# A gated block of windowed attention and routed experts: the attention product in fp32, its output projected three tiles late, the routing of the first half spread over tiles

**Profiler page.** One profiled execution on the slowest core, in us unless ns is written; L12 is line 12 of the kernel. 1 busy time (PEld: TensorE's weight loads), 2 busy tenths in 40 slices (PEclk: granted clock), 3 DMA queues, 4 the chain that ended last, 5 costly groups with the idle time before them and its releaser, 6 DMA issues.

```text
span 323.9 us, 6605 instructions
## 1 busy us (share of the span) xinstructions
PE 209.6 (65%) x2231; PEld 144.1 (44%) x2231; DVE 225.0 (69%) x559; ACT 186.4 (58%) x349; POOL 134.3 (41%) x151
## 2 busy tenths in 40 slices
PE   0447847788769653963610018999999999999300
PEld 0324535455547433841510003666666666666200
DVE  1888766979898998397874004777777777777336
ACT  1245728698889854542110004788888888888321
POOL 8870000624664443006767760243434343434411
PEclk9997989697997975555555556999999999999955
DMA  5664767173272230001113112111111111100084
GB/s 141 158 184 137 216 141 242 25 205 102 96 131 88 99 97 1 2 1 43 49 41 112 60 42 64 43 50 43 51 51 45 45 51 51 38 23 27 1 263 126
DMA packets 39152, 27.43 MB, mean 85 GB/s; under 512 B 16700, under 2 KB 36032, under 8 KB 39120
## 3 DMA queue, kind: packets, MB, share of 16 engines
q1 hardware_dynamic: 33792, 16.42, 19.2%
q0 software_dynamic: 4192, 10.51, 9.9%
q10 hardware_dynamic: 1136, 0.08, 0.2%
HBM read 17.07 MB, written 10.38 MB: 85 GB/s over the span
## 4 chain that ended last, share of the span: by engine, by line
PE 32%; DVE 31%; ACT 15%; issue 9%; DMA 6%; POOL 5%; SPq 1%; ACTq 0%; POOLq 0%; DVEq 0%
PE bank L703 25%; POOL routed L506 5%; DVE QE L1209 4%; DVE QE L1199 4%; ACT QE L666 4%; PE bank L914 4%; ACT QE L662 4%; ACT P L632 3%; DMA VB<-expert_out 2%; DVE MX L1100 2%; DVE X L982 2%; DMA X<-in_x_dram 2%; ACT PH L634 2%; DVE C L1217 1%; DVE PL L1136 1%
## 5 line engine op out<-in xcount | busy, mean ns | idle before, releaser
L519 POOL DMA_INDIRECT expert_out<-QE,XG x39 | 40.7, 1044 | 74.0 <-DVE QE L1205 71.1
L703 PE MATMUL bank<-WE,XGT 128*128 x234 | 59.3, 391 | 1.0 <-DVE XGT L1190 0.9
L670 ACT ACTIVATE QE<-bank 128x512 f16<-128x512 f16 x78 | 45.8, 588 | 6.3 <-PE bank L914 6.2
L662 ACT ACTIVATE QE<-bank 128x512 f32<-128x512 f32 x39 | 23.3, 597 | 38.5 <-PE bank L703 36.9
L506 POOL DMA_INDIRECT routed<-QKX,pos x32 | 31.4, 980 | 29.3 <-DVE pos L1085 20.2
L1136 DVE TENSOR_TENSOR PL<-P,PH 128x512 f16<-128x512 f32 x32 | 28.8, 911 | 11.4 <-ACT PH L634 10.9
L1199 DVE TENSOR_TENSOR QE<-QE,bank 128x512 f32<-128x512 f32 x39 | 26.8, 688 | 8.8 <-ACT QE L662 8.6
L1209 DVE TENSOR_TENSOR QE<-QE 128x512 f16<-128x512 f32 x39 | 27.0, 692 | 8.5 <-ACT QE L666 7.3
L703 PE MATMUL bank<-WE,QE 128*128 x312 | 32.1, 246 | 0.8 <-DVE QE L1205 0.8
L703 PEld LDWEIGHTS bank<-WE,XGT 128*128 128x128 f16 x234 | 21.8, 100 | 21.5 <-issue 3.5
L1190 DVE COPY XGT<-bank 128x256 f16<-128x256 f16 x39 | 11.4, 291 | 27.1 <-PE bank L884 27.1
(11 more groups left out here) (166 smaller groups left out, 453.1 us busy)
## 6 DMA issues: line engine op xcount, KB each, us to landing
parts<-QKX SPq DMA_DIRECT2D x28, 128.0 KB, 2.6
XG<-routed SPq DMA_DIRECT2D x39, 64.5 KB, 1.8
WS<-in_L_ffn_Wg_dram POOLq DMA_DIRECT2D x8, 256.0 KB, 2.9
WS<-in_L_ffn_Wu_dram POOLq DMA_DIRECT2D x8, 256.0 KB, 3.1
WS<-in_L_ffn_Wd_dram POOLq DMA_DIRECT2D x8, 256.0 KB, 4.4
KS<-parts SPq DMA_DIRECT2D x4, 512.0 KB
VB<-expert_out SPq DMA_DIRECT2D x4, 512.0 KB, 5.7
QE<-parts SPq DMA_DIRECT2D x16, 96.0 KB
```

What stands on the lines that cost most here:

```text
L519: pool.indirect_dma_start(out=expert_out[:, :], out_offset=bass.IndirectOffsetOnAxis(ap=XG[:, u, 2 * D:XW].bitcast(I32), axis=0), in_=YS[: ...
L662: act.activation(SG[:, s % 2, :], bank[s % 2][:, :], ACT.Silu).then_inc(s_silu, 1)
L670: return act.activation(HT[:, p, k, :], bank[4 + p][:, :].bitcast(F16)[:, H * k:H * k + H], ACT.Copy)
L703: return pe.matmul(o, a, b, start=start, stop=stop, skip_group_check=True)
```

**Old kernel.**

| | us |
|---|---|
| median of 3 runs | 327.85 (325.75 to 328.73) |
| the profiled execution, its own time | 325.72 |
| its span | 323.9 |
| busy in the span: TensorE, its weight loads | 209.6, 144.1 |
| VectorE, ScalarE, GpSimd | 225.0, 186.4, 134.3 |
| first maxima of the attention start | 43.03 |
| normalising (L1109) of every second tile starts, middle of the attention | 85.12, 95.42, 105.73 |
| normalising of the last tile starts | 146.37 |
| first scatter of the second half of the tokens starts | 168.75 |
| DMA of the last scatter | 187.99 to 190.27 |

**Reference program.**

```python
def sliding_window_attn(q, k, v):            # 32 sequences of 64 tokens, 16 heads of 8; nb = 1 here
    qb = q.reshape(Bq, H, nb, 64, D)
    kc, vc = ctx(k), ctx(v)                  # the block before (here masked zeros) and the block itself
    scores = einsum('bhnrd,bhncd->bhnrc', qb, kc)
    scores = where(band & not_before_start, scores, -inf)
    return einsum('bhnrc,bhncd->bhnrd', softmax(scores), vc)
...
x = x + tanh(g_xattn) * (attn(layernorm(x) @ wq.T + bq, ctx @ wk.T + bk, ctx @ wv.T + bv) @ wo.T + bo)
n = layernorm(x)
gates, experts = softmax(top_k(n @ Wr + br, 2))          # 2 of 8 experts for each token
x = x + tanh(g_ffn) * sum(gate_e * (silu(n @ Wg[e]) * (n @ Wu[e])) @ Wd[e])
```

**Modification.**

- The exponential of a tile stays in fp32 (two buffers) and is multiplied with fp32 values in 16 matmuls of 64 rows by 18 columns; before there were 32 matmuls with fp16 pairs, 36 and 18 columns wide. The copies to fp16, the subtraction, the copy of the values and the sum over halves are gone, with their semaphores.
- The turning and projection of the attention's output (O, OT) run three tiles behind the scores instead of two, in the other bank, and O has four buffers.
- ScalarE and GpSimd split half an expert in every tile instead of a whole one in every second tile.
- The routing work of the first eight tiles is done one step a tile: scale of the norm at tile 10, norms at 11 and 12, fp16 rows for the experts at 13 and 14, choice of experts at 15; the count and the places come after the last tile. Before, these steps stood in tiles 12 to 15, and the rows of the second quarter came after the attention.

The core of the diff:

```diff
-        VB = sb("VB", [P, NT, HEADS, 36], F16)
-        VW = HEADS * 36
-        VR = sb("VR", [P, 4, VW], F16)
+        VB = sb("VB", [P, NT, HEADS, 18], F32)
         VBf = VB[:, :, :, :].rearrange("p t h w -> p (t h w)")
         MX = sb("MX", [P, 2, 8, 2], F32)
-        P32 = sb("P32", [P, 2, 512], F32)
-        PH = sb("PH", [P, 2, 1024], F16)
-        PL = sb("PL", [P, 2, 1024], F16)
-        SM = sb("SM", [P, 8, 18], F32)
+        P32 = sb("P32", [P, 2, 1024], F32)
...
-        O = sb("O", [P, 2, D], F32)
+        O = sb("O", [P, 4, D], F32)
...
+            def high_halves(e, k):
 
                 act.wait_ge(s_ws[e % 2], 48 * (e // 2 + 1))
-                act.activation(WE[:, e * EW:e * EW + 2 * H],
-                               WS[:, e % 2, 0:2, :].rearrange("p k n -> p (k n)"), ACT.Copy)
-                act.activation(down_half(e, 0),
-                               WS[:, e % 2, 2, :].rearrange("p (h n) -> p h n", h=HC), ACT.Copy).then_inc(s_wh[e % 2], 1)
-
-            def values(t):
-
...
             def follow(t):
+                if t >= LAG:
+                    output_out(t - LAG)
                 if t == NT - 2:
+                    normed_out(0)
+                if t == NT - 1:
                     normed_out(1)
+                if t >= 2:
+                    act.wait_ge(s_pv, t - 1)
                 for gp in (0, 1):
                     act.wait_ge(s_st[gp], t + 1)
-                    if t > 0:
-                        act.wait_ge(s_pl[gp], t)
-                    act.activation(P32[:, gp, :], bank[2 + gp][:, :], ACT.Exp).then_inc(s_exp[gp], 1)
-                    act.wait_ge(s_exp[gp], t + 1)
-                    act.activation(PH[:, t % 2, 512 * gp:512 * gp + 512], P32[:, gp, :], ACT.Copy).then_inc(s_ph[gp], 1)
-                    if gp == 0 and t >= 2:
-                        output_out(t - 2)
-                if t != NT - 1:
-                    act.wait_ge(s_mt, t + 2)
-                    shift(t + 1)
-                    values(t + 1)
-                if t % 2 and t != NT - 1:
-                    weights_high(t // 2)
-
-                if t == NT - 3:
-                    normed_out(0)
+                    act.activation(P32[:, t % 2, 512 * gp:512 * gp + 512], bank[2 + gp][:, :], ACT.Exp).then_inc(s_exp[gp], 1)
+                    if gp == 0 and t != NT - 1:
+                        act.wait_ge(s_mt, t + 2)
+                        shift(t + 1)
+                high_halves(t // 2, t % 2)
 
             attention(lead, follow)
 
-            output_out(NT - 2)
-            output_out(NT - 1)
-            weights_high(E - 1)
+            for t in range(NT - LAG, NT):
+                output_out(t)
...
             def turn_output(t):
-
+                pe.wait_ge(s_o, t + 1)
 
                 for b in (0, 1):
                     at = P + P * b
-                    tr = pe.transpose(bank[6][0:64, at:at + P], O[:, t % 2, 64 * b:64 * b + 64], ident[:, :])
+                    tr = pe.transpose(bank[6][0:64, at:at + P], O[:, t % 4, 64 * b:64 * b + 64], ident[:, :])
                 tr.then_inc(s_ot, 1)
 
             def project(t):
                 pe.wait_ge(s_otev, t + 1)
-                mm(bank[4 + t % 2][:, OCOL:OCOL + P], OT[:, t % 2, :], WO[:, :], True, True).then_inc(s_op, 1)
+                if t + 1 < NT:
+                    pe.wait_ge(s_o, t + 2)
+                if t >= 2:
+                    pe.wait_ge(s_x2, t - 1)
+                mm(bank[5 - t % 2][:, OCOL:OCOL + P], OT[:, t % 2, :], WO[:, :], True, True).then_inc(s_op, 1)
...
             def products(t):
 
 
-                pe.wait_ge(s_pl[1], t + 1)
+                pe.wait_ge(s_exp[1], t + 1)
                 if t >= 2:
-                    pe.wait_ge(s_x2, t - 1)
+                    pe.wait_ge(s_o, t - 1)
+                if t >= LAG:
+                    pe.wait_ge(s_x2, t - LAG + 1)
                 for g in range(4):
                     for r in range(4):
-                        r1, at = 64 * (r % 2), 36 * (2 * g + r // 2)
-                        col, at_v = 256 * g + 64 * r, 36 * (4 * g + r)
-                        mm(bank[4 + t % 2][r1:r1 + 64, at:at + 36], PH[:, t % 2, col:col + 64], VR[:, t % 4, at_v:at_v + 36],
-                           g == 0 and r < 2)
-                        pv = mm(bank[4 + t % 2][r1:r1 + 64, at:at + 18], PL[:, t % 2, col:col + 64], VR[:, t % 4, at_v:at_v + 18], False, True)
+                        r1, at, col = 64 * (r % 2), 18 * (2 * g + r // 2), 256 * g + 64 * r
+                        pv = mm(bank[4 + t % 2][r1:r1 + 64, at:at + 18], P32[:, t % 2, col:col + 64], VB[:, t, 4 * g + r, :],
+                                g == 0 and r < 2, True)
                 pv.then_inc(s_pv, 1)
 
             def follow(t):
                 q, at_q = t // 4, P * (t % 4)
                 pe.wait_ge(s_shift, t + 1)
-                if t == NT - 2:
-                    pe.wait_ge(s_max, NT)
-                if t < NT - 1:
-                    max_rows(t + 1)
-                if t == NT - 2:
-                    turn_normed(1)
+                if t >= LAG:
+                    turn_output(t - LAG)
                 if t == 0:
+                    pe.wait_ge(s_hi, 3 * NQ)
                     pe.wait_ge(s_lo, 3 * NQ)
                     pe.wait_ge(s_wperm, 2)
 
                     mm(bank[7][:, 0:P], bvb[:, :], WO[:, :], True, True).then_inc(s_bias, 1)
 
                 for gp in (0, 1):
-                    if gp == 1 and t >= 2:
-                        pe.wait_ge(s_o, t - 1)
+                    if t > 0:
+                        pe.wait_ge(s_exp[gp], t)
                     for g2 in (0, 1):
                         for rp in (0, 1):
                             at = 256 * g2 + 128 * rp
                             mm(bank[2 + gp][:, at:at + P], shift_w[:, 4 * rp + 2 * gp + g2, :],
                                shift_m[:, t % 2, :], g2 == 0 and rp == 0)
-                    if gp == 1 and t >= 2:
-                        turn_output(t - 2)
                     for g2 in (0, 1):
                         for b in (0, 1):
                             g, toks = 2 * gp + g2, slice(at_q + 64 * b, at_q + 64 * b + 64)
                             st = mm(bank[2 + gp][64 * b:64 * b + 64, 256 * g2:256 * g2 + 256],
                                     KS[:, q % 2, g, toks], QE[:, q % 2, g, 2 * (t % 4) + b, :, :].rearrange("p r q -> p (r q)"), False, True)
                     st.then_inc(s_st[gp], 1)
-                if t == NT - 1:
-                    count(0)
+                    if gp == 0 and t < NT - 1:
+                        pe.wait_ge(s_max, t + 2)
+                        if t >= LAG:
+                            pe.wait_ge(s_otev, t - LAG + 1)
+                        max_rows(t + 1)
                 if t > 0:
                     products(t - 1)
-                if t >= 2:
-                    project(t - 2)
+                if t >= LAG:
+                    project(t - LAG)
                 if t == NT - 3:
                     turn_normed(0)
                 if t == NT - 2:
+                    turn_normed(1)
+                if t == NT - 1:
                     route(0, 0)
                     route(0, 1)
 
             attention(lead, follow)
-            pe.wait_ge(s_o, NT - 1)
-            turn_output(NT - 2)
+            turn_output(NT - LAG)
             products(NT - 1)
-            project(NT - 2)
-            pe.wait_ge(s_o, NT)
-            turn_output(NT - 1)
-            project(NT - 1)
+            project(NT - LAG)
+            for t in range(NT - LAG + 1, NT):
+                turn_output(t)
+                project(t)
+            count(0)
...
                 dve.wait_ge(s_hi, 3 * t + 3)
-                for b in (0, 1):
-                    last = dve.scalar_tensor_tensor(out=VB[:, 4 * t:4 * t + 4, :, 18 + 9 * b:26 + 9 * b],
-                                                    in0=bank[6 + par][:, :].rearrange("p (t h d) -> p t h d", t=4, d=HD),
-                                                    scalar=half_b[:, b:b + 1], in1=VB[:, 4 * t:4 * t + 4, :, 9 * b:9 * b + 8],
-                                                    op0=ALU.mult, op1=ALU.subtract)
-                last.then_inc(s_lo, 1)
+                dve.tensor_scalar(VB[:, 4 * t:4 * t + 4, :, 9:17], bank[6 + par][:, :].rearrange("p (t h d) -> p t h d", t=4, d=HD),
+                                  half_b[:, 1:2], None, ALU.mult).then_inc(s_lo, 1)
...
             def normalise(t):
 
                 dve.wait_ge(s_pv, t + 1)
-                pv = bank[4 + t % 2][:, 0:288].rearrange("p (v w) -> p v w", w=36)
-                step(dve.tensor_reduce(SM[:, :, :], pv.rearrange("p v (k w) -> p v w k", k=2), AX.X, ALU.add))
-                sm = SM[:, :, :].rearrange("p v (b w) -> p v b w", b=2)
-                step(dve.reciprocal(RS[:, :, :], sm[:, :, :, 8]))
-                dve.tensor_tensor(O[:, t % 2, :].rearrange("p (b v d) -> p v b d", b=2, d=HD),
```

(136 more changed lines are left out.)

**Predicted.** With ScalarE and VectorE relieved, TensorE was taken to set the attention pace. Savings of 8 us over ten tiles and about 4 us in the last five, less about 5 us at the scatter, net about 7 us: 321 us, range 311 to 332.

**Outcome.** The kernel now needs 5.5% less time.

| | us |
|---|---|
| before, median of 6 runs | 327.01 |
| with the change, median of 6 runs | 308.94 (307.85 to 312.22) |
| ratio, 95% interval | 0.9453 (0.9412 to 0.9493) |
| the profiled execution after, its own time and its span | 312.22, 310.5 |
| busy in the span: TensorE, its weight loads | 212.7, 151.2 |

The change takes 18 us off; 321 us with a range of 311 to 332 had been forecast. The profiled execution after is the slowest of its six, so the two traces show 13.4 us (323.9 to 310.5) of the 18.

What follows compares the result with a forecast made beforehand.

Steps and rivals of the forecast that it cites:

- ScalarE and VectorE set the tile: Attention stage: these two engines and the hops between them set about 5.15 us a tile; the change leaves each roughly 2.8 us.
- The fp32 product: TensorE, attention: 16 fp32 products, probably two passes each, 1.7 us a tile at full clock against about 0.5 to 1.0.
- The pace: Attention stage, TensorE setting it: 4.2 to 4.4 us a tile, saving about 0.8 us on each.
- 8 us from ten tiles: Attention, ten tiles: about 0.8 us saved on each, 8 us in all.
- The start of the kernel: Work before tile 0 is normalised: the prediction had no term for a gain there.
- 4 us from the last five tiles: Last five attention tiles, where routing work is spread and the clock was 0.50: about 4 us saved.
- 5 us lost by a late scatter: After attention: expert choice one tile later, count and places after the last three projections; scatter loses about 5 us of gain.
- The way to a slower kernel: Attention: fp32 loads meet a half clock throughout, about 6.3 us a tile, 338 us; slower by over 1% given 0.17.

**Why the prediction was wrong.**

The main cause of the gain: the attention product in fp32 from one exponential, without the copies, subtractions and the second pass over the values that the fp16 halves needed. Put into the kernel before without the other parts, it took the time from 327.2 to 301.5 us, 25.7 us off. The other parts of the change gave back about 7.4 us, and 308.94 us were measured. The prediction had the direction and the mechanism, and sized it at 12 us: 8 in the first ten tiles and 4 in the last five, less 5 for a later scatter, which made 321 us.

The steps that failed are the price of the fp32 product on TensorE, forecast at 1.7 us a tile where 0.99 us was measured, the start of the kernel, put at nothing where the trace has 9.65 us, and the last five tiles, put at 4 us where it has 9.1. The ten tiles in between gave nothing in the trace instead of 8 us, so up to tile 10 the sum (9.65 against 8 us) is near by luck. The traces place 13.4 us of the 18; the other 4.7 us are in no trace. A tile's end is the start of its normalising on VectorE, and times from tile to tile run between these.

- **ScalarE and VectorE set the tile, and are relieved to about 2.8 us each: right.** In undisturbed tiles of 3.99 us ScalarE is busy 2.8 us, VectorE 2.3, and TensorE nearly all the time (7.66 of 8 us).
- **The fp32 product, forecast at 1.7 us a tile at full clock: the first step that failed.** It took 0.99 us at full clock and 1.77 us at half. The forecast halved the 0.21 us of a router pass with 128 columns, seen at half clock, to 0.1 us for 64 columns, and again to 0.05 us for the full clock. The halving by the clock is right: at full clock, in the changed kernel without the later loads of weights, the router's passes took 0.106 us each (16 in 1.70 us). The halving by the columns is not: measured were 0.031 us at full clock (0.99 / 32) and 0.055 us at half (1.77 / 32), some 0.3 of a router pass. The router's passes all load 128 columns, while the product's load 64 and write alternately to two halves of the output's rows; that this is the reason was not tried. The Trainium skill, page "TensorE: Matmul & The Clock Gate", section "Weight-path perf modes", says that the load of weights scales with the column count and not with bytes. These two shapes do not show it: half the columns took 0.27 to 0.29 of the time.
- **The pace, forecast at 4.2 to 4.4 us a tile: too slow.** It is 3.99 us with the whole change and 3.77 us with the product alone, before 5.15.
- **8 us from ten tiles: the product alone gave 11.1 us, the whole change none in its trace** (51.81 us in both). The forecast looked at no load. Half of an expert is split in every tile there, so expert 2's weights are wanted at tile 4, and their load was issued at 59.84 us and landed near 69 while the DMA engines were full; tile 3 to 4 took 8.12 us. With the product alone they were wanted a tile later, ScalarE still waited 3.30 us, and one tile took 7.28 us. Without the loads of experts 2 to 7 the changed kernel took 298.0 us, 11 us less, and its ten tiles 44.55 us. Between 50 and 62 us TensorE also ran at the half clock: the first three tiles took 16.45 us, with the product alone 10.15. That stretch alone does not explain the loss, for two more kernels with the same attention were at full clock there (1.00 from 50 to 70 us with the old preparation of the values put back, from 53 to 65 us with the count moved forward) and still reach tile 10 at 101.07 and 99.56 us, the changed kernel at 100.80, without the loads at 91.52.
- **The start of the kernel: left out of the forecast.** One pass over the values on ScalarE and on VectorE instead of two, and no clear of the fp16 tile, bring the first maximum from 43.03 to 37.15 us. In the changed kernel this does not reach the end: with the old preparation put back the time was 310.0 us against 308.9, within the intervals. The two are level at tile 3 already (65.34 and 65.44 us), when ScalarE's wait for weights has only begun; the changed kernel had lost its lead in a wait for score operands and at the half clock.
- **4 us from the last five tiles: 9.1 in the trace.** The product and the spread steps win them together: from tile 9 to 15 the product alone takes 37.62 us, with the spread steps 30.82, and TensorE's clock from 95 to 110 us was 0.96 there, where it was 0.50 from 100 to 120 us with the product alone. Without the product the steps win nothing (40.8 against 40.6 us), and by themselves they made the kernel before 1.3% slower.
- **5 us lost by a late scatter: right.** In the trace 6.6 us are lost up to the first scatter and 1.2 won back inside it; with the count and the places moved ahead of the last product the kernel took 302.1 us, and its last scatter came 5.7 us sooner after the last normalising.
- **The way to a slower kernel, 6.3 us a tile at the half clock: right for a tile, wrong as a state.** Tile 1 to 2 took 6.18 us in the half-clock stretch; the clock came back after it.

Not settled: how the 8.7 us between the product with spread routing (300.2 us) and the whole change divide between the third tile of lag and the half experts.

**To carry to other kernels.**

Price a small fp32 matmul from a stream with the same columns and the same placement, and set against it every copy, subtraction and reduction that the split into halves needs, those of the preparation too. Before counting the gain of a faster stage, look at what feeds it: here the loads of the weights were issued at a time that the stage did not set (GpSimd first stood before a store until 55.80 us), and the gain of ten tiles was lost to them. When steps are spread over a loop, look at where the last of them now stands: the count behind the last projection cost 5.7 us, since GpSimd's scatters followed each other to the end with 0.30 us between them.

**What the runs showed of the hardware.**

- The clock stayed at 0.50 from 50 to 62 us in the changed kernel although TensorE's records fill those 12.00 us; it had stood idle 1.10 us before, waiting for operands. With the product alone, in the same stage, it stayed at 1.00 from 45 to 69 us, and with the old preparation of the values put back at 1.00 from 50 to 70 us. The Trainium skill, page "TensorE: Matmul & The Clock Gate", section "What's actually happening", says that activity releases the half clock; these 12 us do not show it, and why is open.
- VectorE stood idle 1.71 us before a clear of 512 fp16 elements in the kernel before, and 1.68 us in the kernel with that clear put back; no releaser is shown. GpSimd was clearing SBUF at that time, and without the clear no such gap is there. What held it was not tried.
- An fp32 pass with 64 stationary columns, writing alternately to two halves of the output's rows, took 0.031 us at full clock and 0.055 us at half (18 moving columns); one with 128 stationary columns took 0.106 us and 0.205 us (8 moving columns).
